# Layer 0 of a gated cross-attention stack: the maximum-only score halves dealt out one by one, GpSimd's side work held back, and layer 1's head weights in two halves

## The chip, the cores and the metric

The kernel runs on one core of one Trainium2 chip. The metric is the device time of that core in microseconds (us). The kernel before takes 1620.23 us (median of 3 runs, 1620.19 to 1627.7).

## The reference

Two layers run over 16 tiles (batch entries) of 100 tokens with 256 features; the context of each tile has 361 rows. Each layer is a cross-attention with 16 heads of 16 features, then a mixture of experts, each added to the residual `x` through a `tanh` gate. Cut to what matters here:

```
# layer 0: softmax over the context (the usual axis), then wo, norm, dense ff, norm
scores = einsum('bhtd,bhsd->bhts', Q, K) * scale
attn   = softmax(scores, axis=-1)
ctx    = einsum('bhts,bhsd->bhtd', attn, V);  x = layer_norm(tgt + ctx @ wo + bo)
# layer 1: softmax over the HEADS (axis=1), then values and Wo
energy = einsum('bhqd,bhkd->bhqk', Qh, Kh) * scale
attn   = softmax(energy, axis=1)
out    = einsum('bhqk,bhkd->bhqd', attn, Vh)
```

Between the two come the experts of layer 0 (8 experts, top 2) and after layer 1's attention those of layer 1 (16 experts, top 4); the change does not touch them.

## The kernel before, in words

The program is written by hand: each engine has its own stream of instructions, in the order in which the Python code emits them, and waits on semaphores counted. No scheduler moves anything.

**Layer 0, attention, one tile per turn of a loop.** TensorE's turn for tile b (`attn0` in the tensor block, line 1503) does two things at once. It computes the transposed scores of tile b in six *rounds* (`s_round`, h = 0 to 5): each round puts the running maximum and the scores of two of four row groups into PSUM banks 4 and 5 (`b_half`, `b_head`, lines 1435 and 1442), and ScalarE's `exp0` (line 588) reads them out. It also computes plain scores of tile b+1, only so that VectorE can take their maxima: eight *maximum-only halves* a = 0 to 7 (`a_half`, `a_head`, line 1421), even ones into PSUM banks 0 and 1, odd ones into 2 and 3. `a_half` for half a waits until VectorE has reduced half a-2 (`mx_done`, reductions at line 848). After the eighth reduction VectorE splits the maxima into three bf16 parts (`max_parts`, lines 857 to 860, four short instructions, each waiting for the one before), and TensorE's next turn transposes them (`max_transpose`, line 1469); VectorE spreads them over rows (`max_rows`, line 865), and only then may round 0 start. Before, halves 0 and 1 stand together at the head (`a_round`), and round h carries half h+2.

Around the rounds stand the projections of the next tile's keys and values (`k_proj` 1337, `v_proj` 1348), the value product of the same tile (`values0` 1483), the transposes of the tile before (`c_transpose` 1492, `at_transpose` 1499) and its output projection (`wo_proj` 1356). VectorE's turn (`attn0`, line 889) interleaves the maxima, `c_norm` (874, 875; it raises `norm_done0`), `v_evac0` (819), and `wo_add0` (881, 885, 776).

GpSimd has a side loop over b (line 464): `blockdiag` (357) builds the queries of tile b as soon as the scores of tile b-2 are done, at the end of TensorE's turn b-2, and then, without another wait on the attention, its side work: `bias_step` (418 to 424) for b = 2 to 5, `scale` (434 to 442) for b = 6, 10, 14, and `norm1_apply` (449, 453, 454) for b = 7, 11, 15.

**Layer 1, attention.** Each tile is worked in three chunks of context rows (121, 121, 119). VectorE's turn for a chunk: maximum over heads (1222), subtraction for two banks (1229), then `head_sum` of the chunk before: three folding additions (1200 to 1202), a last one (1203) and the reciprocal (1206). GpSimd's `head_weights` (495) multiplies that chunk's exponentials by the reciprocal, in place, and TensorE's `values1` (1791) uses them; after chunk 1 GpSimd also does a `blockdiag`.

Of the kernel before, what the change touches and what calls it, by code (L numbers as in the profile page):

```python
# [12 lines left out]
ALU = mybir.AluOpType  # L13
# [8 lines left out]
NT, TQ, D = 16, 100, 256  # L22
# [3 lines left out]
H, HD = 16, 16  # L26
# [3 lines left out]
QUAD = 4  # L30
# [49 lines left out]
def build(nc, a, out):  # L80
    with ExitStack() as ctx:
# [251 lines left out]
        def _(pool):  # L333
# [130 lines left out]
            for b in range(2, NT):  # L464
                blockdiag(0, b, b % 2, True)
                if b == 2:
                    pool.wait_ge(sem("in_br"), 16 * 18)
                if b in (2, 3, 4, 5):
                    bias_step(b - 2)
                if b % QUAD == 2 and b > 2:  # L470
                    scale((b - 6) // QUAD, NT)
                if b % QUAD == 3 and b > 3:
                    norm1_apply((b - 7) // QUAD)
# [16 lines left out]
            def head_weights(b, par, wait, more):  # L490
                for ch, (k0, kn) in enumerate(KCH):
                    pool.wait_ge(sem("rcp_done1"), 3 * b + ch + 1)
                    e = EH[ch][0:kn].rearrange("p a (h t) -> p (a h) t", h=QUAD)
                    r = SMH[0:kn, ch, :].rearrange("p (a t) -> p a t", a=1)
                    nc.gpsimd.tensor_tensor(e, e, r.to_broadcast([kn, H, TQ]), ALU.mult).then_inc(sem("p_done1"), 1)  # L495
                    if ch == 1 and more:
                        blockdiag(1, b + 2, par, wait)
# [18 lines left out]
        def _(act):  # L516
# [66 lines left out]
            def exp0(b, h):  # L583

                k, rp = h // 2, 1 - h % 2
                kn = KCH[k][1]
                act.wait_ge(sem("s_done0"), 6 * b + h + 1)
                nc.scalar.activation(E0T[k][0:kn, 2 * rp:2 * rp + 2, :], PS[0:kn, 4:6, 0:N4],  # L588
                                     ACT.Exp).then_inc(sem("exp_done"), 1)
# [181 lines left out]
        def _(dve):  # L771
# [117 lines left out]
            def attn0(b, par, first, last, ch):  # L889

                max_rows(b)
                if not last:
                    a_max(b + 1, 0)
                    a_max(b + 1, 1)
                    a_max(b + 1, 2)
                if not first:
                    c_norm(b - 1, ch)
                if not last:
                    a_max(b + 1, 3)
                    v_evac0(b + 1, 1 - par, 0, 7, 0, 1)  # L900
                    v_evac0(b + 1, 1 - par, 1, 7, D, 1)
                    a_max(b + 1, 4)
                    a_max(b + 1, 5)
                if not first:
                    wo_add0(b - 1, 1 - par)
                if not last:
                    a_max(b + 1, 6)
                    v_evac0(b + 1, 1 - par, 2, 7)
                    a_max(b + 1, 7)
                    max_parts(b + 1, ch)  # L910
# [284 lines left out]
            def head_sum(b, c):  # L1195
# [9 lines left out]
                dve.wait_ge(sem("hsum_done1"), 3 * b + c + 1)  # L1205
                nc.vector.reciprocal(SMH[0:kn, c, :], SMH[0:kn, c, :]).then_inc(sem("rcp_done1"), 1)  # L1206

# [99 lines left out]
        def _(pe):  # L1307
# [117 lines left out]
            def b_half(b, par, h, first):  # L1425

                if h == 0:
                    pe.wait_ge(sem("nm_ready"), b + 1)
                if h or not first:
                    pe.wait_ge(sem("exp_done"), 6 * b + h)  # L1430
                k0, kn = KCH[h // 2]
                for i in range(2):
                    r = 2 * (1 - h % 2) + i
                    rows = slice(32 * r, 32 * r + 32)
                    mm(PS[0:kn, 4 + i, 0:N4], ONB[rows, 0:kn], NMB[rows], start=True, stop=False)  # L1435

            def b_head(par, h, c, i):

                k0, kn = KCH[h // 2]
                r = 2 * (1 - h % 2) + i  # L1440
                rows = slice(32 * r, 32 * r + 32)
# [5 lines left out]
            def s_round(b, par, h, first, last):  # L1447

                if not last:
                    a_half(b + 1, h + 2)  # L1450
                b_half(b, par, h, first)
                for i in range(2):
                    if not last:
                        a_head(1 - par, h + 2, i)
                    b_head(par, h, 0, i)
                for i in range(2):
                    b_head(par, h, 1, i)

            def a_round(t, par, a, wait=True):

                for x in (a, a + 1):
                    a_half(t, x, wait or x > 1)
                    for i in range(2):
                        a_head(par, x, i)

# [37 lines left out]
            def attn0(b, par, first, k_next, ctw):  # L1503
# [3 lines left out]
                max_transpose(b)  # L1507
                a_round(b + 1, 1 - par, 0)
                s_round(b, par, 0, first, False)
                k_proj(0, 1 - par, 1)  # L1510
                if not first:
                    c_transpose(b - 1)
                s_round(b, par, 1, first, False)
# [15 lines left out]
                v_proj(0, 1 - par, 2, 7)  # L1529
                s_round(b, par, 5, first, False)  # L1530
                if k_next:
                    pe.wait_ge(sem(f"in_ct{par}"), ctw)
# [248 lines left out]
            def values1(b, par, c):  # L1781
                k0, kn = KCH[c]
                pe.wait_ge(sem("p_done1"), 3 * b + c + 1)
                if c == 0:
# [164 lines left out]
```

## Time and profile before

| what | value |
|---|---|
| median of 3 runs | 1620.23 us |
| profiled execution, its own time | 1625.4 us |
| its span, first to last instruction | 1623.6 us |
| TensorE busy | 1357.9 us, 84% of the span |
| VectorE busy | 887.2 us, 55% |
| ScalarE busy | 467.9 us, 29% |
| GpSimd busy | 523.1 us, 32% |
| mean granted TensorE clock | 0.917 |
| layer 0 attention loop | about 43 to 335 us |
| layer 1 attention loop | about 926 to 1260 us |

The page gives the busy share of each engine, the share of the span in 40 slices, the chain of work that ended last, and groups of instructions with the idle time before them. A clock of 1.00 is the full granted TensorE clock (2.4 GHz), 0.5 the lower level (1.2 GHz).

### The profile page before, as it was taken

How to read it: one execution, taken by the hardware profiler on the slowest of the kernel's cores; microseconds unless marked ns; L12 is line 12 of the kernel's file. 1: busy time of each engine (PE TensorE's matmuls, PEld its weight loads, DVE VectorE, ACT ScalarE, POOL GpSimd, SP SyncE). 2: the span in 40 equal slices, each digit the busy share in tenths (PEclk: the TensorE clock that was granted, in tenths of full speed). 3: DMA queues.
4: the chain of work that ended last, by engine and by line, in shares of the span. 5: the costliest groups of instructions: out<-in, count | busy, mean ns of one | idle time of the engine just before them, and what ended most of it. 6: DMA issues, size and time to landing. Idle time of an engine off the chain costs nothing.

```text
span 1623.6 us, 26384 instructions
## 1 busy us (share of the span) xinstructions
PE 1357.9 (84%) x9414; PEld 839.2 (52%) x9415; DVE 887.2 (55%) x1736; ACT 467.9 (29%) x949; POOL 523.1 (32%) x424
## 2 busy tenths in 40 slices
PE   7879999999965999999995789999997417999970
PEld 3556666666652555555553455555554414666640
DVE  5566666626653000000003699999998595555536
ACT  2323333331201222222221333333332112444430
POOL 4131213300002111111111156656665234555540
PEclk9989999999977999999997899999997557999995
DMA  9100000003062000000003500000000501222236
GB/s 287 37 19 18 18 18 27 10 2 127 15 235 70 23 26 23 23 26 23 23 20 110 193 19 18 18 18 18 18 9 1 199 0 49 78 78 78 78 77 187
DMA packets 62537, 93.93 MB, mean 58 GB/s; under 512 B 6688, under 2 KB 43496, under 8 KB 62496
## 3 DMA queue, kind: packets, MB, share of 16 engines
q1 hardware_dynamic: 53184, 67.94, 13.3%
q0 software_dynamic: 9312, 25.44, 5.2%
q8 instruction: 26, 0.43, 0.1%
q14 instruction: 15, 0.12, 0.0%
HBM read 75.72 MB, written 17.63 MB: 57 GB/s over the span
## 4 chain that ended last, share of the span: by engine, by line
PE 67%; DVE 16%; issue 8%; ACT 3%; POOL 3%; DMA 2%; SPq 2%; DVEq 0%; POOLq 0%; ACTq 0%
PE PS L1686 7%; PE PS L1698 7%; PE PS L1847 7%; PE PS L1727 7%; PE PS L1348 4%; DVE head_max L1222 4%; PE PS L1776 3%; PE PS L1337 3%; PE PS L1583 3%; PE PS L1421 3%; PE PS L1442 2%; PE PS L1483 2%; PE PS L1571 2%; PE PS L1767 2%; PE PS L1435 2%
## 5 line engine op out<-in xcount | busy, mean ns | idle before, releaser
L495 POOL TENSOR_TENSOR arena<-arena,head_sum 121x1600 f32<-121x1600 f32 (+1 forms) x48 | 171.3, 3568 | 150.4 <-DVE head_sum L1206 150.4
L366 POOL DMA_INDIRECT work<-tokens,token_of_row x97 | 94.2, 971 | 270.3 <-PE PS L1673 257.5
L1135 DVE TENSOR_TENSOR work<-work,PS 128x512 f32<-128x512 f32 x32 | 22.0, 688 | 233.9 <-PE PS L1698 233.9
L373 POOL DMA_INDIRECT pairs_y<-work,pair_of_row x97 | 95.7, 987 | 142.8 <-ACT work L675 141.9
L848 DVE TENSOR_REDUCE neg_max<-PS 100x2 f32<-100x722 f32 x128 | 114.9, 908 | 48.3 <-PE PS L1421 46.2
L1686 PE MATMUL PS<-arena,work 128*128 x516 | 130.5, 385 | 0.0
L1847 PE MATMUL PS<-arena,work 128*128 x260 | 124.0, 599 | 0.0
L1698 PE MATMUL PS<-arena,work 128*128 x256 | 122.0, 598 | 0.0
L1337 PE MATMUL PS<-arena 128*128 128x361 f32 x256 | 101.1, 532 | 19.3 <-DMA arena<-in_ctx_t 10.9
L357 POOL TENSOR_TENSOR arena<-arena,consts 128x200 f32<-128x200 f32 x64 | 45.2, 727 | 221.7 <-PE PS L1442 221.2
L1727 PE MATMUL PS<-arena,work 128*128 x256 | 115.1, 592 | 0.0
L1421 PE MATMUL PS<-arena 32*100 32x361 f32 x512 | 100.1, 521 | 1.1 <-issue 0.7
L718 ACT ACTIVATE arena<-PS 121x800 f32<-121x800 f32 (+1 forms) x48 | 40.2, 837 | 207.5 <-PE PS L1776 207.5
L1348 PE MATMUL PS<-arena 128*121 128x256 f32 (+1 forms) x384 | 99.3, 390 | 0.0
L1686 PEld LDWEIGHTS PS<-arena,work 128*128 128x128 f32 x516 | 90.1, 189 | 10.7 <-issue 0.3
L1222 DVE TENSOR_REDUCE head_max<-PS 121x100 f32<-121x1600 f32 (+1 forms) x48 | 85.6, 1783 | 17.2 <-PE PS L1767 17.2
L1767 PE MATMUL PS<-arena 32*121 32x200 f32 (+1 forms) x768 | 75.7, 373 | 19.8 <-ACT arena L718 19.1
L1776 PE MATMUL PS<-head_max,arena 121*121 121x400 f32 (+1 forms) x192 | 78.9, 534 | 13.9 <-DVE head_max L1222 13.2
L1442 PE MATMUL PS<-arena 32*121 32x200 f32 (+1 forms) x768 | 83.4, 336 | 0.0
L588 ACT ACTIVATE work<-PS 121x800 f32<-121x800 f32 (+1 forms) x64 | 53.6, 837 | 93.5 <-PE PS L1442 93.5
L1280 DVE TENSOR_SCALAR work<-PS 128x256 f32<-128x256 f32 x65 | 27.6, 424 | 95.5 <-PE PS L1847 95.5
L669 ACT ACTIVATE work<-PS 128x256 f32<-128x256 f32 x97 | 37.0, 382 | 144.6 <-PE PS L1673 144.6
(241 smaller groups left out, 2508.8 us busy)
## 6 DMA issues: line engine op xcount, KB each, us to landing
arena<-in_L_ffn_w SPq DMA_DIRECT2D x40, 512.0 KB, 8.7
arena<-in_ctx_t SPq DMA_DIRECT2D x32, 361.0 KB, 3.0
arena<-in_L_ffn_wg SPq DMA_DIRECT2D x8, 1024.0 KB, 8.3
arena<-pairs_y SPq DMA_DIRECT2D x8, 800.0 KB
arena<-in_L_ffn_w SPq DMA_DIRECT2D x16, 256.0 KB, 8.9
tokens<-arena SPq DMA_DIRECT2D x8, 400.0 KB
work<-pairs_y SPq DMA_DIRECT2D x16, 200.0 KB
arena<-in_L_xattn_w SPq DMA_DIRECT2D x2, 1024.0 KB, 11.8
```

The lines of the kernel that those rows point to most:

```text
L495: nc.gpsimd.tensor_tensor(e, e, r.to_broadcast([kn, H, TQ]), ALU.mult).then_inc(sem("p_done1"), 1)
L848: nc.vector.tensor_reduce(NMX4[0:TQ, 2 * (a % 2):2 * (a % 2) + 2, a // 2], PS[0:TQ, 2 * (a % 2):2 * (a % 2) + 2, 0:NK], axis=AX.X, op=ALU. ...
L1222: nc.vector.tensor_reduce(MXH[0:kn], s4.rearrange("p a h t -> p t a h"), axis=AX.XY, op=ALU.max).then_inc(sem("hmax_done1"), 1)
L1337: ins = mm(PS[:, bank or (7 if l == 0 else 6 + m), 0:NK], WK[:, k, m * P:(m + 1) * P], CT[par][:, k, :], start=(k == 0), stop=(k == KD - 1))
L1348: ins = mm(ps, CT[par][:, k, k0:k0 + kn], WV[:, k, :], start=(k == 0 and l == 0), stop=(k == KD - 1))
L1421: ins = mm(PS[0:TQ, r, 0:NK], QB[par][rows, c, j, :], KT[par][rows, c, :], start=True, stop=True)
L1442: ins = mm(PS[0:kn, 4 + i, c * 2 * TQ:(c + 1) * 2 * TQ], KT[par][rows, c, k0:k0 + kn], QB[par][rows, c].rearrange("p j t -> p (j t)"), sta ...
L1686: ins = mm(PS[:, 3, 0:D], wk(3072 + k * P, P), row(off + o3 + k * D, D), start=False, stop=(k == nk - 1))
L1698: ins = mm(PS[:, m, :], wk(512 + par * D + k * P, P), row(off + m * 1024 + k * F0, F0), start=False, stop=(k == KD - 1))
L1727: ins = mm(PS[:, 2, :], wk(2048 + k * P, P), row(off + 2048 + k * F0, F0), start=False, stop=(k == 3))
L1776: ins = mm(PS[0:kn, bk, 0:N4].rearrange("p (h t) -> p h t", h=QUAD), NEG[0:kn, 0:kn], MXH[0:kn].unsqueeze(1).to_broadcast([kn, QUAD, TQ]), ...
L1847: ins = mm(PS[:, par, :], wk(512 + par * D + k * P, P), row(off + k * 512, 512), start=False, stop=(k == KD - 1))
```

## The change

In layer 0 the eight halves stand one at the head of the turn (`a_alone` 0), one in each round (round h carries half h+1), and one behind round 5 (`a_alone` 7). `c_transpose` of the tile before moves from behind round 0's `k_proj` to behind the lone half 0. The row groups of the rounds are mirrored, so that the half and the scores of a round still lie on different row groups. VectorE's order follows. GpSimd's side work gets a wait on `norm_done0`. In layer 1 the reciprocal and the product of `head_weights` are done in two halves of 50 tokens.

```diff
@@ GpSimd's side loop
                 if b == 2:
                     pool.wait_ge(sem("in_br"), 16 * 18)
+                if b < 6 or b % QUAD > 1:
+                    pool.wait_ge(sem("norm_done0"), b - 1)
                 if b in (2, 3, 4, 5):
                     bias_step(b - 2)
@@ head_weights
-                    pool.wait_ge(sem("rcp_done1"), 3 * b + ch + 1)
-                    e = EH[ch][0:kn].rearrange("p a (h t) -> p (a h) t", h=QUAD)
-                    r = SMH[0:kn, ch, :].rearrange("p (a t) -> p a t", a=1)
-                    nc.gpsimd.tensor_tensor(e, e, r.to_broadcast([kn, H, TQ]), ALU.mult).then_inc(sem("p_done1"), 1)
+                    for i in range(2):
+                        pool.wait_ge(sem("rcp_done1"), 6 * b + 2 * ch + i + 1)
+                        t = slice(i * TQ // 2, (i + 1) * TQ // 2)
+                        e = EH[ch][0:kn].rearrange("p a (h t) -> p (a h) t", h=QUAD)[:, :, t]
+                        r = SMH[0:kn, ch, t].rearrange("p (a t) -> p a t", a=1)
+                        nc.gpsimd.tensor_tensor(e, e, r.to_broadcast([kn, H, TQ // 2]), ALU.mult).then_inc(
+                            sem("p_done1"), 1)
@@ VectorE, attn0
                     a_max(b + 1, 0)
                     a_max(b + 1, 1)
-                    a_max(b + 1, 2)
                 if not first:
                     c_norm(b - 1, ch)
                 if not last:
-                    a_max(b + 1, 3)
+                    a_max(b + 1, 2)
                     v_evac0(b + 1, 1 - par, 0, 7, 0, 1)
                     v_evac0(b + 1, 1 - par, 1, 7, D, 1)
+                    a_max(b + 1, 3)
                     a_max(b + 1, 4)
-                    a_max(b + 1, 5)
                 if not first:
                     wo_add0(b - 1, 1 - par)
                 if not last:
+                    a_max(b + 1, 5)
+                    v_evac0(b + 1, 1 - par, 2, 7)
                     a_max(b + 1, 6)
-                    v_evac0(b + 1, 1 - par, 2, 7)
                     a_max(b + 1, 7)
@@ VectorE, head_sum of layer 1
-                nc.vector.reciprocal(SMH[0:kn, c, :], SMH[0:kn, c, :]).then_inc(sem("rcp_done1"), 1)
+                for i in range(2):
+                    s = SMH[0:kn, c, i * TQ // 2:(i + 1) * TQ // 2]
+                    nc.vector.reciprocal(s, s).then_inc(sem("rcp_done1"), 1)
@@ TensorE, s_round, a_round -> a_alone, attn0 (b_half and b_head: r = 2 * (h % 2) + i; exp0: rp = h % 2)
                 if not last:
-                    a_half(b + 1, h + 2)
+                    a_half(b + 1, h + 1)
...
-            def a_round(t, par, a, wait=True):
-
-                for x in (a, a + 1):
-                    a_half(t, x, wait or x > 1)
-                    for i in range(2):
-                        a_head(par, x, i)
+            def a_alone(t, par, a, wait=True):
+
+                a_half(t, a, wait)
+                for i in range(2):
+                    a_head(par, a, i)
...
                 max_transpose(b)
-                a_round(b + 1, 1 - par, 0)
+                a_alone(b + 1, 1 - par, 0)
+                if not first:
+                    c_transpose(b - 1)
                 s_round(b, par, 0, first, False)
                 k_proj(0, 1 - par, 1)
-                if not first:
-                    c_transpose(b - 1)
...
                 s_round(b, par, 5, first, False)
+                a_alone(b + 1, 1 - par, 7)
                 if k_next:
@@ TensorE, values1
-                pe.wait_ge(sem("p_done1"), 3 * b + c + 1)
+                pe.wait_ge(sem("p_done1"), 6 * b + 2 * c + 2)
```

TensorE, from the last scores of one turn to the head of the next, before (119x200 are the scores of round 5, 100x361 x2 is one maximum-only half, 128x361 `k_proj`, 32x100 `values0`, 128x100 `max_transpose`, 100x128 `c_transpose`):

```order
L1442 MATMUL PS<-arena 119x200 x3
L1532 ISA
L1533 ISA
L1337 MATMUL PS<-arena 128x361 x2
L1473 REGISTER_ALU
L1483 MATMUL PS<-work,arena 32x100 x16
L1469 MATMUL PS<-arena 128x100
L1409 ISA
L1415 ISA
L1421 MATMUL PS<-arena 100x361 x4
L1415 REGISTER_ALU
L1430 REGISTER_ALU
```

The same place now, from behind round 5:

```order
L1422 REGISTER_ALU
L1428 MATMUL PS<-arena 100x361 x2
L1539 ISA
L1540 ISA
L1344 MATMUL PS<-arena 128x361 x2
L1479 REGISTER_ALU
L1489 MATMUL PS<-work,arena 32x100 x16
L1475 MATMUL PS<-arena 128x100
L1416 ISA
L1422 ISA
L1428 MATMUL PS<-arena 100x361 x2
L1498 MATMUL PS<-consts,arena 100x128 x4
```

The pair of halves at the head became one half, the other stands behind round 5, and `c_transpose` stands ahead of round 0.

GpSimd, the side loop of layer 0 at b = 2, with the waits of each instruction (357 is `blockdiag`, 418 to 420 the first bias step):

```order
 L357 TENSOR_TENSOR arena<-arena,consts 128x200 [waits s_done0,q_evac0]
 L357 TENSOR_TENSOR arena<-arena,consts 128x200
-L418 CAST bias_rows<-arena 96x1792 [waits qb_done0,in_br]
+L418 CAST bias_rows<-arena 96x1792 [waits qb_done0,norm_done0,in_br]
 L419 TENSOR_TENSOR arena<-arena,bias_rows 96x1792 [waits pool_chain]
 L420 CAST bias_rows<-arena 32x1792 [waits pool_chain]
```

Nothing changes place here: the bias step stays behind `blockdiag` and gets one more wait.

GpSimd, layer 1, the products of a turn, the first of them shown as it is now (499 is now the line of the product):

```order
-L492 REGISTER_ALU
-L495 TENSOR_TENSOR arena<-arena,head_sum 119x1600
-L492 REGISTER_ALU
-L495 TENSOR_TENSOR arena<-arena,head_sum 121x1600
-L492 REGISTER_ALU
-L495 TENSOR_TENSOR arena<-arena,head_sum 121x1600
+L495 REGISTER_ALU
+L499 TENSOR_TENSOR arena<-arena,head_sum 119x16x50
+L495 REGISTER_ALU
+L499 TENSOR_TENSOR arena<-arena,head_sum 119x16x50
```

Each product over 1600 elements became two over 16 rows of 50.

## Rows read from the trace of the kernel before

**Rows 1.** Busy time by stretch: start:end, length, busy us, PEclk, DMA share, GB/s.
```profile
88.57:112.23 23.66, 20.91 (x220) 13.60 (x220) 13.72 (x21) 6.99 (x10) 5.14 (x6) 0.80 0.07 18
209.21:227.29 18.08, 17.00 (x223) 11.48 (x219) 11.70 (x21) 6.99 (x10) 1.81 (x6) 1.00 0.07 20
1107.41:1127.93 20.52, 18.56 (x199) 11.28 (x188) 19.67 (x27) 7.03 (x15) 12.40 (x5) 1.00 0.06 18
```
**Rows 2.** Timeline of TensorE, `max_transpose`: start, length, what, [idle before <-releaser].
```profile
64.21 0.22 PE L1469 MATMUL PS<-arena 100*128 100x100 bf16 x1 [1.06 <-DVE arena L860]
88.57 0.27 PE L1469 MATMUL PS<-arena 100*128 100x100 bf16 x1 [4.44 <-DVE arena L860]
112.23 0.22 PE L1469 MATMUL PS<-arena 100*128 100x100 bf16 x1 [1.65 <-DVE arena L860]
133.80 0.22 PE L1469 MATMUL PS<-arena 100*128 100x100 bf16 x1 [1.64 <-DVE arena L860]
154.97 0.22 PE L1469 MATMUL PS<-arena 100*128 100x100 bf16 x1
...
317.69 0.22 PE L1469 MATMUL PS<-arena 100*128 100x100 bf16 x1
335.39 0.20 PE L1469 MATMUL PS<-arena 100*128 100x100 bf16 x1
```
**Rows 3.** Timeline of VectorE and GpSimd, second bias step.
```profile
84.87 3.59 POOL L423 TENSOR_TENSOR arena<-arena,bias_rows 32x1792 f32<-32x1792 f32 x1
85.08 3.43 DVE L860 TENSOR_TENSOR arena<-arena 100x16 bf16<-100x16 f32 x1
```
**Rows 4.** Timeline of TensorE, an undisturbed tile: `values0`, the pair, round 0, `k_proj`.
```profile
208.39 0.89 PE L1483 MATMUL PS<-work,arena 119*32 119x100 f32 x32
...
209.36 0.87 PE L1421 MATMUL PS<-arena 32*100 32x361 f32 x8
211.31 0.38 PE L1435 MATMUL PS<-arena 32*121 32x400 bf16 x2 [1.08 <-DVE neg_max L848]
...
212.29 1.48 PE L1337 MATMUL PS<-arena 128*128 128x361 f32 x4
```
**Rows 5.** Timeline of TensorE ahead of the loop: one half alone, then a projection.
```profile
38.79 0.85 PE L1421 MATMUL PS<-arena 32*100 32x361 f32 x4
39.58 1.61 PE L1387 MATMUL PS<-arena 128*128 128x400 f32 x4
```
**Rows 6.** Timeline of VectorE at a tile's end: last maximum, last part.
```profile
224.99 0.91 DVE L848 TENSOR_REDUCE neg_max<-PS 100x2 f32<-100x722 f32 x1 [0.39 <-PE PS L1421]
...
226.74 0.20 DVE L860 TENSOR_TENSOR arena<-arena 100x16 bf16<-100x16 f32 x1
```
**Rows 7.** Timeline: VectorE's residual addition; GpSimd's `norm1_apply`, first and last row.
```profile
221.90 0.43 DVE L885 TENSOR_TENSOR arena<-arena,tmp_row 100x256 f32 x1 [0.16 <-DVE tmp_row L881]
...
244.29 4.85 POOL L449 TENSOR_SCALAR arena<-arena,mean_var,rstd 100x256 f32<-100x256 f32 x4
...
251.66 2.35 POOL L454 TENSOR_TENSOR arena<-arena 100x1024 f32<-100x1024 f32 x1
```
**Rows 8.** Timeline of VectorE and GpSimd, one chunk of layer 1.
```profile
1114.70 0.78 DVE L1206 RECIPROCAL head_sum<-head_sum 119x100 f32<-119x100 f32 x1
...
1115.56 3.56 POOL L495 TENSOR_TENSOR arena<-arena,head_sum 119x1600 f32<-119x1600 f32 x1 [2.02 <-DVE head_sum L1206]
...
1118.26 1.72 DVE L1200 TENSOR_TENSOR work<-arena 121x800 f32<-121x800 f32 x1
```
**Rows 9.** Instructions of one line: ns min/median/max, first and last start, forms.
```profile
L1200 DVE TENSOR_TENSOR work<-arena x48: 981/1732/2502, 935.0 to 1254.1; 121x800 f32<-121x800 f32 x32, 119x800 f32<-119x800 f32 x16
L874 DVE RECIPROCAL arena<-PS x16: 257/258/259, 71.0 to 357.7; 100x16 f32<-100x16 f32 x16
L357 POOL TENSOR_TENSOR arena<-arena,consts x64: 512/522/1365, 17.9 to 1214.5; 128x200 f32<-128x200 f32 x64
L399 POOL TENSOR_TENSOR arena<-arena,consts x4: 3972/4003/5123, 1327.0 to 1338.8; 100x1040 bf16<-100x1040 bf16 x4
L399 POOL TENSOR_TENSOR work<-work,consts x2: 3096/3126/3157, 493.5 to 496.6; 100x512 bf16<-100x512 bf16 x2
```

More of the change, by code:

```diff
@@ L583, in exp0 @@
             def exp0(b, h):
-                k, rp = h // 2, 1 - h % 2
+                k, rp = h // 2, h % 2
                 kn = KCH[k][1]
@@ L1432, in b_half @@
                 for i in range(2):
-                    r = 2 * (1 - h % 2) + i
+                    r = 2 * (h % 2) + i
                     rows = slice(32 * r, 32 * r + 32)
@@ L1439, in b_head @@
                 k0, kn = KCH[h // 2]
-                r = 2 * (1 - h % 2) + i
+                r = 2 * (h % 2) + i
                 rows = slice(32 * r, 32 * r + 32)
@@ L1453, in s_round @@
                     if not last:
-                        a_head(1 - par, h + 2, i)
+                        a_head(1 - par, h + 1, i)
                     b_head(par, h, 0, i)
```

## The prediction, made before the changed kernel ran

> **What bounds the kernel now.** I read the clock and busy time by stretch first, then one tile of each attention loop in the timeline, then the waits in those two loops. The reader should see three things. In layer 0 an undisturbed tile lasts 18.08 us and TensorE is busy 17.00 us of it at full clock [rows 1]; its one large gap is at the head, where round 0 waits 1.08 us for a VectorE maximum [rows 4]. The four tiles from 64.21 to 154.97 are longer: 90.76 us where four undisturbed ones take 72.32 [rows 2]. They begin behind waits of 1.06, 4.44, 1.65 and 1.64 us for `max_parts`. In layer 1 VectorE is the bound: busy 19.67 of 20.52 us [rows 1].
>
> **A lock that both layers share.** VectorE's last part of the maximum, 100x16 elements, lasts 3.43 us from 85.08; GpSimd's bias step began a 3.59 us subtraction at 84.87 [rows 3]. One ends at 88.51, the other at 88.46: VectorE stood still until GpSimd was through. In layer 1 `head_sum`'s first addition takes 0.98 us at its shortest, 1.73 in the median [rows 9]. In the chunk shown it starts at 1118.26, GpSimd's product ends at 1119.12, and the addition at 1119.98, 0.86 later [rows 8]. The maximum and the subtraction, whose large operand is in PSUM, are not held up by the product beside them. So who holds the path matters, and for how long after the other asks. The Trainium skill, "SBUF — State Buffer", section "Who interferes with whom", says it so: a VectorE instruction with two SBUF inputs and a GpSimd instruction that reads SBUF exclude one another, and the first to start keeps the path for its whole length. The trace agrees (3.43 us for a 16-element row), and the rule also speaks against one part of this change, below.
>
> **Part 1, halves dealt out, steady tile.** The pair starts at 209.36 and round 0 at 211.31: 1.95 us. A half alone takes as long as the pair: 0.85 us, and the next matmul starts 0.79 after it [rows 5], against 0.87 for two halves on four row groups [rows 4]. So the pair's work is 0.79 and the wait 1.16. Now the head is one half (0.79), then `c_transpose`, which is only moved (it costs the same behind `k_proj`) and covers the wait for `max_rows`; round 0 needs no new maximum. Gain 1.16, price 0.79 for the second lone half behind round 5: 0.37 a tile.
> What is late next is the end of the tile. A maximum starts 0.90 after its half. From the start of half 7 VectorE thus needs 0.90, then the 1.95 from the last maximum to the last part (224.99 to 226.94 [rows 6]), in sum 2.85 and 0.06 to wake TensorE. TensorE in this time has half 7 (0.79), `k_proj` (1.4) and `values0` (0.83), 3.02 (starts, so lengths less overlap) [rows 4]. The wait stays away by 0.11 us only. The end of maximum 6 (round start + 0.92 + 0.91) falls before half 7's result. The other halves have their maximum two halves back done a round early. A steady tile is 17.71.
>
> **Part 2, the side work held back.** It now starts behind `c_norm` instead of beside `max_parts`. From `max_transpose` on: 0.15, half 0 0.79, `c_transpose` some 0.45, so round 0 at 1.4 (2.10 before [rows 4]); maximum 1 starts 0.92 after it and takes 0.91 [rows 6], `c_norm` some 0.8 (estimate from its 0.26 reciprocal [rows 9] and an addition of 256 elements like the 0.43 one [rows 7]): 4.0 us into the tile. A long bias step takes 1.67 + 3.6 + 1.67 us and ends near 11.2; `blockdiag` queued behind it is asked for at 14.7. VectorE's work there (maxima, `v_evac0`) reads PSUM; its first two-SBUF instruction is the residual addition, at 221.90 - 209.21 = 12.69 before [rows 7], 11.5 now, 1.15 earlier as all in mid-tile. So the bias steps hit nothing. The four tiles lose their waits (the 1.06 before 64.21 belongs to the tile before). Of their 18.44 us surplus, 4.44 + 1.65 + 1.64 = 7.73 are waits, and 10.7 is matmuls at the lower clock behind them: the stretch 88.57 to 112.23 shows 0.80 where undisturbed tiles show 1.00 [rows 1]. If waits of over 1 us no longer follow one another, the clock has no cause to fall. I take 1 us of residue: 90.76 - 4 x 17.71 - 1 = 18.9. The bounds are 9.2 (7.73 + 4 x 0.37, clock loss stays) and 19.9.
> First tile: 1.16 - 0.79 + 1.06 = 1.4.
> Here the rule speaks against the change. `norm1_apply` lasts 9.7 us (244.29 to 254.01 [rows 7]) and now runs from 4.0 to 13.8, its last addition (2.35 us) from 11.4. VectorE asks for the residual addition at 11.5. Who is first wins. If GpSimd is, the addition ends at 14.0 instead of 12.0, maximum 5 at 15.5, half 7 waits for it (0.8), and the parts come 1.0 late. Three tiles have this work (two among the nine, one the last). The margin is 0.1 us, GpSimd's way; I take 3.0, bounds 0 and 3.6.
> Nine tiles from 154.97 to 317.69: 9 x 0.37 = 3.3, less 2.0, is 1.3. The last (17.70 [rows 2]) already ends on the parts, without `k_proj` as cover: 0.1 less 1.0, -0.9. Layer 0: 1.4 + 18.9 + 1.3 - 0.9 = 20.7, bounds 10 and 25.
>
> **Part 3, layer 1.** A reciprocal of 100 takes 0.78 [rows 8], of 16 elements 0.26 [rows 9]; linear, 50 take 0.47. Two, overlapped by some 0.08, are 0.07 dearer for VectorE. GpSimd starts 0.08 after the first: 0.55 after the reciprocals begin, where it was 0.86. The half product is not in the trace. Between 200 elements in 0.52 and 1600 in 3.56 [rows 9, 8], 800 take 1.82; two 3.64, against 3.56. By the bounds: 3.56 (splitting is free) and, from the bf16 rows (16 rows of 65 in 4.00, 16 rows of 32 in 3.13, so 1.65 ns an element and 2.3 us that don't shrink), 3.56 - 800 x 1.65 ns = 2.24 each, 4.48. Those ran beside VectorE's own two-SBUF work, and 1024 elements in four rows take 2.35 [rows 7], the same 2.2 ns an element as 16 rows of 100: I take 3.64. GpSimd's end comes at 0.55 + 3.64 = 4.19 instead of 4.42, and the addition that waits for it 0.23 earlier. It asks at 3.56 + 0.07, still too early, so it gets all of the 0.23. About 30 of 48 chunks are so held (the median row). The others (behind a `blockdiag`, or unheld) gain 0.1 or lose 0.07 to 0.25, in sum -0.6. Layer 1: 30 x 0.23 - 0.6 = 6.3. Values and scores have over 1 us of slack there. Bounds: +9 (3.56), -29 (4.48 on all 48), and +6.3 - 30 x 0.31 = -3 if the reciprocals hold GpSimd off until both are done.
>
> **Sum.** 20.7 + 6.3 = 27.0. The profiled execution took 1625.4 us (span 1623.6), 5.2 over the median of the runs, 1620.23; it would become 1598.4, and the median 1593.2. As an unprofiled run may have less clock loss to give back, I forecast 1595.
>
> **Rivals.**
> A. The waits go but the clock stays low in the first tiles. For it: the first `k_proj` of the loop runs behind pauses that remain. Against: nine tiles with a 1.08 wait each run at full clock. Gain 20.7 - 8.7 + 6.3 = 18: 1602.
> B. Layer 1 gains nothing or loses 3 us because the two reciprocals keep GpSimd off, or the second costs more than 0.07. For it: both only read SBUF, and no row has them beside GpSimd. Against: one input each. Gain 17 to 21: 1602.
> C. Slower: a half product pays per row, 2.24 us. Then each chunk's addition ends 4.48 + 0.55 - 4.42 = 0.61 later, 48 times 29 us, on VectorE, which is the bound. 1620.2 - 20.7 + 29 = 1629. It decides from 4.2 to 4.3 us for two halves on (20.7 / 48 = 0.43 above 3.87, where the addition ends as before). For it the bf16 rows, against it the 2.35 us row.
> D. The change trades one wait for another: VectorE's parts come later than `values0`, with only 0.11 us in hand. At 0.3 us late a tile, layer 0's steady gain is gone: 1599. Part of the forecast's own range.
>
> **Numbers.** Forecast with D 0.67; A 0.13, B 0.12, C 0.04, any mixture that leaves the time within the noise 0.04. About 0.5% (8 us, below 1612 and above 1628) is what a measurement of this kernel tells from no change. Faster by more than that: forecast, and nearly all of A and B, 0.90; same 0.07; slower 0.03. The range goes from 1586 (all clock loss gone, the tie won, products at 3.56) to 1608 (A and B together).
>
> **What would show it.** Right: `max_transpose` every 17.7 us from the second tile on, no wait on line 860's successor in the first five; clock near 1.00 from 64 to 155 us; round 0 without a wait on a maximum; a last `norm1_apply` addition under the residual addition in three tiles of 18.7; a half product near 1.83 us, `head_sum`'s first addition near 1.45. Wrong: half products over 2.1 us, or the low clock in those tiles without waits, or a tile over 18.1.

## The result, and the profile after

The changed kernel takes 1597.8 us (median of 4 runs, 1594.0 to 1601.6) where the kernel before, run beside it, took 1621.5: a ratio of 0.985, interval 0.981 to 0.989. A second measurement in six runs gave 1597.2 us and 0.985 (0.982 to 0.987). The profiled execution took 1594.04 us, its span 1592.2 at a mean clock of 0.927, where before it was 1623.6 at 0.917. TensorE is busy 1350.2 us (85%), VectorE 875.4 (55%), GpSimd 531.5 (33%).

Where the time went, by the starts of `max_transpose` and of layer 1's 48 head maxima, in the trace of before, of after, and of a second trace of after:

| stretch, us | before | after | after, second trace |
|---|---|---|---|
| to the first `max_transpose` | 43.2 | 44.6 | 43.9 |
| to the last one (15 tiles) | 292.2 | 267.5 | 267.5 |
| to the first head maximum | 591.0 | 590.8 | 592.7 |
| to the last head maximum | 319.8 | 313.9 | 316.4 |
| to the end | 377.4 | 375.4 | 376.4 |
| span | 1623.6 | 1592.2 | 1596.9 |

Layer 0's loop gave 24.7 us, twice the same. Layer 1's gave 5.9 in one trace and 3.4 in the other. Outside the two loops the trace of before has 1011.6 us, those of after 1010.8 and 1013.0, and the experiments below, but for number 8, between 1005.5 and 1013.2: executions scatter there by some us, whatever the change. The trace of before stands 3.9 us above the median of its runs, that of after 3.7 below; together these are the difference between the 31.4 us of the spans and the 24 of the medians.

The busy time by stretch of the changed kernel (start:end, length, busy us of TensorE, its weight loads, VectorE, ScalarE, GpSimd, granted clock, DMA share, GB/s), for the first three tiles, the seventh, and one tile of layer 1:

```profile
44.58:62.25 17.67, 15.79 (x211) 10.87 (x209) 9.60 (x16) 6.71 (x9) 1.00 (x2) 1.00 0.24 47
62.25:79.91 17.66, 17.66 (x223) 11.71 (x220) 11.46 (x21) 6.99 (x10) 7.93 (x5) 1.00 0.08 23
79.91:97.57 17.66, 17.66 (x223) 11.71 (x220) 11.45 (x21) 6.99 (x10) 7.93 (x5) 1.00 0.08 24
...
150.55:169.13 18.58, 17.91 (x224) 11.65 (x220) 13.29 (x21) 6.99 (x10) 10.59 (x8) 1.00 0.07 20
...
1075.04:1095.22 20.18, 18.35 (x195) 11.26 (x189) 19.24 (x30) 7.03 (x15) 13.01 (x8) 1.00 0.06 18
```

Against [rows 1], read three columns. A steady tile has 17.66 us busy of 17.66: no pause of TensorE is left in this view, where it had 17.00 of 18.08. The clock is 1.00 from the first tile on. And where GpSimd is busy longest, 10.59 us, VectorE's busy time grows from 11.45 to 13.29 for the same 21 instructions: it stands still somewhere. The layer 1 tile is 20.18 us where one of before was 20.52.

The timeline of TensorE in the changed kernel, from the end of one steady tile into the next, then the end of that tile with VectorE beside it (start, length, what):

```profile
203.62 0.89 PE L1489 MATMUL PS<-work,arena 119*32 119x100 f32 x32
204.45 0.22 PE L1475 MATMUL PS<-arena 100*128 100x100 bf16 x1
204.59 0.85 PE L1428 MATMUL PS<-arena 32*100 32x361 f32 x4
205.38 0.64 PE L1498 MATMUL PS<-consts,arena 128*100 128x128 f32 x4
205.95 0.38 PE L1442 MATMUL PS<-arena 32*121 32x400 bf16 x2
...
206.94 1.48 PE L1344 MATMUL PS<-arena 128*128 128x361 f32 x4
...
219.17 0.77 PE L1428 MATMUL PS<-arena 32*100 32x361 f32 x4
219.20 1.73 DVE L853 TENSOR_REDUCE neg_max<-PS 100x2 f32<-100x722 f32 x2 [0.39 <-PE PS L1428]
219.87 1.48 PE L1344 MATMUL PS<-arena 128*128 128x361 f32 x4
...
221.28 0.89 PE L1489 MATMUL PS<-work,arena 119*32 119x100 f32 x32
...
221.61 0.19 DVE L865 TENSOR_TENSOR arena<-arena 100x16 bf16<-100x16 f32 x1
222.11 0.22 PE L1475 MATMUL PS<-arena 100*128 100x100 bf16 x1
```

Where [rows 4] had a gap of 1.08 us in front of round 0, round 0 (line 1442) now follows `c_transpose` without a bracket, 1.36 us after the lone half. At the end the last part is finished at 221.80, 0.31 before `max_transpose` starts, so nothing waits there either.

GpSimd's bias step and `c_norm` in the changed kernel:

```profile
83.45 0.42 DVE L880 TENSOR_TENSOR arena<-PS,arena 100x256 f32<-100x256 f32 x1
83.94 1.67 POOL L422 CAST bias_rows<-arena 32x1792 bf16<-32x1792 f32 x1 [5.64 <-DVE arena L880]
85.69 3.59 POOL L423 TENSOR_TENSOR arena<-arena,bias_rows 32x1792 f32<-32x1792 f32 x1
```

The subtraction of [rows 3] is as long as it was, 3.59 us, but runs in the middle of the turn, beside maxima that read PSUM. The three tiles with a `norm1_apply` collide instead, as here at its last addition:

```profile
162.01 2.36 POOL L454 TENSOR_TENSOR arena<-arena 100x1024 f32<-100x1024 f32 x1
162.21 2.45 DVE L890 TENSOR_TENSOR arena<-arena,tmp_row 100x256 f32 x1 [0.16 <-DVE tmp_row L886]
164.81 0.43 DVE L781 BATCH_NORM_STATS2 bn_stats<-arena  x1 [0.15 <-DVE arena L890]
165.16 0.89 DVE L853 TENSOR_REDUCE neg_max<-PS 100x2 f32<-100x722 f32 x1
...
166.10 0.85 PE L1428 MATMUL PS<-arena 32*100 32x361 f32 x4 [0.67 <-DVE neg_max L853]
```

GpSimd was first by 0.20 us, the residual addition took 2.45 us instead of 0.43 [rows 7], maximum 5 came late, and half 7 waited 0.67 us for it. The tile lasts 18.58. In the other two such tiles the residual addition takes 2.43 and 2.56 us.

Layer 1, one chunk of the changed kernel:

```profile
1075.04 0.79 DVE L1213 RECIPROCAL head_sum<-head_sum 121x50 f32<-121x50 f32 x2
1075.58 3.76 POOL L499 TENSOR_TENSOR arena<-arena,head_sum 121x800 f32<-121x800 f32 x2 [2.73 <-DVE head_sum L1213]
1077.54 1.05 DVE L1236 TENSOR_TENSOR arena<-PS,head_max 119x400 f32<-119x400 f32 x2
1078.51 1.67 DVE L1205 TENSOR_TENSOR work<-arena 121x800 f32<-121x800 f32 x1
```

GpSimd starts 0.54 us after the reciprocals, and is through 4.30 after them, where it was 4.42 [rows 8]; the first addition ends 0.84 later.

### The profile page after: what moved, and what is told of

The parts are those of the page before. It is cut to its first block, busy times and chain, and to the rows that moved or that the text cites. A ratio compares the mean times of both kernels' runs of the same rounds, so it can differ in the third digit from the quotient of the medians.

```text
span 1592.2 us, 26558 instructions
## 1 busy us (share of the span) xinstructions
PE 1350.2 (85%) x9414; PEld 836.3 (53%) x9415; DVE 875.4 (55%) x1784; ACT 468.3 (29%) x949; POOL 531.5 (33%) x472
## 4 chain that ended last, share of the span: by engine, by line
PE 60%; DVE 23%; issue 9%; POOL 3%; DMA 2%; SPq 1%; ACT 1%; DVEq 0%; POOLq 0%; ACTq 0%
PE PS L1693 7%; PE PS L1705 7%; PE PS L1854 7%; PE PS L1734 7%; DVE head_max L1229 5%; DVE work L1205 4%; PE PS L1428 3%; PE PS L1344 3%; PE PS L1590 3%; PE PS L1355 3%; PE PS L1578 2%; PE PS L1489 2%; PE PS L1449 2%; DVE work L1206 2%; DVE arena L1236 2%
## 5 line engine op out<-in xcount | busy, mean ns | idle before, releaser
L499 POOL TENSOR_TENSOR arena<-arena,head_sum 121x800 f32<-121x800 f32 (+1 forms) x96 | 181.2, 1909 | 135.4 <-DVE head_sum L1213 135.4
L366 POOL DMA_INDIRECT work<-tokens,token_of_row x97 | 94.3, 972 | 268.8 <-PE PS L1680 256.0
L1428 PE MATMUL PS<-arena 32*100 32x361 f32 x512 | 107.9, 500 | 2.4 <-DVE neg_max L853 1.8
L1344 PE MATMUL PS<-arena 128*128 128x361 f32 x256 | 94.2, 503 | 18.5 <-DMA arena<-in_ctx_t 9.7
L1774 PE MATMUL PS<-arena 32*121 32x200 f32 (+1 forms) x768 | 73.6, 365 | 20.4 <-ACT arena L723 19.7
L1449 PE MATMUL PS<-arena 32*121 32x200 f32 (+1 forms) x768 | 81.3, 330 | 0.0
```

The costliest lines, as they stand in the source:

```text
L499: nc.gpsimd.tensor_tensor(e, e, r.to_broadcast([kn, H, TQ // 2]), ALU.mult).then_inc(sem("p_done1"), 1)
L1344: ins = mm(PS[:, bank or (7 if l == 0 else 6 + m), 0:NK], WK[:, k, m * P:(m + 1) * P], CT[par][:, k, :], start=(k == 0), stop=(k == KD - 1))
L1428: ins = mm(PS[0:TQ, r, 0:NK], QB[par][rows, c, j, :], KT[par][rows, c, :], start=True, stop=True)
L1449: ins = mm(PS[0:kn, 4 + i, c * 2 * TQ:(c + 1) * 2 * TQ], KT[par][rows, c, k0:k0 + kn], QB[par][rows, c].rearrange("p j t -> p (j t)"), sta ...
```

## The experiments

Each is a kernel on one core, compared with the kernel before on the same chip. Theory: in layer 0 two things must come together, side work out of the way of `max_parts` and the halves dealt out, and in layer 1 the gain is the earlier start of GpSimd's product. The rivals are those of the prediction.

**1. The wait alone.** The kernel before, with only

```diff
+                if b < 6 or b % QUAD > 1:
+                    pool.wait_ge(sem("norm_done0"), b - 1)
```

> The kernel before with nothing but GpSimd's new wait on norm_done0; pair at the head and whole products of layer 1 stay. Theory (lock, and a clock that falls behind it): the waits of 1.06, 4.44, 1.65 and 1.64 us ahead of max_transpose go, and the clock loss of 10.7 us in the first tiles goes with them, although the 1.08 us wait of every tile on a maximum stays. All 15 tiles come to about 18.1 us; the residual addition now comes at 12.7 us into a tile, before norm1_apply's last addition starts (13.2), so no tile of 18.6. Gain 17 to 21 us: about 1601. Rival (the low clock has another cause, start-up or the 1.08 us waits): only the 8.8 us of waits go, tiles 1 to 4 stay at 19 to 22 us, clock in them 0.8 to 0.9: about 1612. Rival (dealt-out halves did the work): under 5 us.

Measured: 1604.8 us, ratio 0.989 (0.988 to 0.991): 17.7 us, where 17 to 21 were expected. The fifteen tiles take 271.0 us; the first 18.27, the last 17.71, the others near 18.08. A stretch as long as a tile, in the place of the formerly slow ones:

```profile
79.24:97.32 18.08, 17.00 (x230) 11.49 (x223) 11.80 (x22) 6.99 (x11) 7.92 (x5) 1.00 0.08 24
```

The 1.08 us pause before round 0 is still in it, and the clock is 1.00. So in the second to the fifth tile the clock's fall came with the waits on `max_parts`, as assumed, and the loop is 21.2 us shorter, where the whole change made it 24.7 shorter. Rival A (the clock stays low without the waits) falls.

The first tile is a case apart. Its first `k_proj` in the trace of before, and in this kernel:

```profile
47.09 2.77 PE L1337 MATMUL PS<-arena 128*128 128x361 f32 x4
47.05 1.48 PE L1339 MATMUL PS<-arena 128*128 128x361 f32 x4
```

Before, the clock was at the lower level there (0.50 from 47.10 to 49.90), ahead of every wait on `max_parts`. TensorE had paused for 0.66 and 0.99 us; in this kernel it pauses as long (0.65 and 0.99) and keeps its clock. The new wait cannot be the reason, as GpSimd was idle in the trace of before for the 30.51 us up to 61.07. Of the 2.7 us that the first tile gained, 1.06 were the wait on the parts; the other 1.7 are not shown to be the new wait's, which leaves it 19.5 of the 21.2. In experiment 3, with the old order, the clock falls at this place too. In none of the ten traces with the halves dealt out does it fall there, and the pause of 0.99 is gone. That the new order guards the first tile is likely, but not shown.

**2. The order alone.** The kernel before with halves, `c_transpose` and VectorE's order as changed, without the wait and without the split of layer 1:

```diff
-                a_round(b + 1, 1 - par, 0)
+                a_alone(b + 1, 1 - par, 0)
...
+                a_alone(b + 1, 1 - par, 7)
```

> Halves dealt out, TensorE's and VectorE's new order and c_transpose moved, but without GpSimd's wait on norm_done0 and with whole products and whole reciprocals in layer 1. Theory: undisturbed tiles at 17.66 us, 0.42 less than 18.08; the bias steps still stand beside max_parts, so the first tiles keep waits of 1 to 4.5 us on the parts, with low clock behind some. The cover at a tile's end is thinner (0.11 us instead of 0.35), so the waits may be 0.2 to 1 us longer each. No tile of 18.6 with norm1_apply. Gain 3 to 9 us: about 1615. Rival (the 1.16 us wait at the head was what let the clock fall, so the order alone also removes the clock loss): tiles 1 to 4 lose most of 10.7 us too: 1605.

Measured: 1624.0 us, ratio 1.000 (0.999 to 1.001, 10 runs). I had expected a gain, and there is none. Late tiles do last 17.57 to 17.85 us, but the early ones got longer by what the late ones won: the fifteen take 292.0 us where before they took 292.2. The second early tile of this kernel, by stretch and in the timeline:

```profile
69.19:95.11 25.92, 20.28 (x219) 13.07 (x220) 17.35 (x21) 6.99 (x10) 7.95 (x5) 0.83 0.06 16
```
```profile
87.91 1.67 POOL L422 CAST bias_rows<-arena 32x1792 bf16<-32x1792 f32 x1
88.31 1.31 DVE L857 CAST arena<-neg_max 100x16 bf16<-100x16 f32 x1
...
89.66 3.61 POOL L423 TENSOR_TENSOR arena<-arena,bias_rows 32x1792 f32<-32x1792 f32 x1
89.87 3.44 DVE L859 CAST arena<-arena 100x16 bf16<-100x16 f32 x1
93.33 1.67 POOL L424 CAST bias_rows<-arena 32x1792 bf16<-32x1792 f32 x1
93.35 1.70 DVE L860 TENSOR_TENSOR arena<-arena 100x16 bf16<-100x16 f32 x1
...
95.11 0.27 PE L1468 MATMUL PS<-arena 100*128 100x100 bf16 x1 [5.58 <-DVE arena L860]
```

With half 7 behind round 5 the parts come later after the scores that release GpSimd. So three parts now meet a GpSimd instruction, one after the other: 1.31, 3.44 and 1.70 us for 16 elements each. Before, two did, the last of [rows 3] and this one:

```profile
83.12 1.67 POOL L422 CAST bias_rows<-arena 32x1792 bf16<-32x1792 f32 x1
83.14 1.69 DVE L858 TENSOR_TENSOR arena<-neg_max,arena 100x16 f32<-100x16 f32 x1
```

TensorE waits 5.65 and 5.58 us at the ends of the first two tiles, where the longest wait was 4.44 [rows 2]. The order is worth something, 3.5 us, only on top of the wait (271.0 to 267.5).

**3. The split of layer 1 alone**, in the kernel before.

```diff
-                nc.vector.reciprocal(SMH[0:kn, c, :], SMH[0:kn, c, :]).then_inc(sem("rcp_done1"), 1)
+                for i in range(2):
+                    s = SMH[0:kn, c, i * TQ // 2:(i + 1) * TQ // 2]
+                    nc.vector.reciprocal(s, s).then_inc(sem("rcp_done1"), 1)
```

(and the product of `head_weights` in the same two halves)

> The kernel before with the reciprocal and the product of layer 1 in two halves, layer 0 untouched. Theory: layer 0 as before, period of a layer 1 tile 20.18 us instead of 20.52, because GpSimd's product ends 0.15 us earlier and VectorE's waiting addition with it; gain 4 to 6 us: about 1616. Rival (the gain of layer 1 comes from other timing, as the earlier end of layer 0): no change of the period, 1621.

Measured: 1617.6 us, ratio 0.996 (0.9945 to 0.9978), 10 runs: 6.3 us, where 4 to 6 were expected. The head maxima of layer 1 span 313.9 us, as in the first trace of the changed kernel, against 319.8. Rival B (layer 1 gains nothing or loses) falls: the interval does not reach 1.

**4. GpSimd's last addition yields.** The changed kernel, with a wait ahead of `norm1_apply`'s second addition until the residual addition of the tile is done:

```diff
+                pool.wait_ge(sem("wo_added0"), (q + 1) * QUAD + 2)
```

> The changed kernel, with one more wait on GpSimd: norm1_apply's second addition (line 454) waits until VectorE's residual addition of the same turn is done (wo_added0). Theory: the addition that was held 2.4 us runs in 0.43, half 7 and the parts are in time, and the tiles of 18.58, 18.55 and 18.36 come to 17.66, 17.66 and about 17.6: 2.5 us less than the changed kernel. GpSimd's last addition ends 14.4 us into the tile, before blockdiag is asked for at 14.7. Rival (these tiles are long because GpSimd's work itself is long, or the next blockdiag comes late): the tiles stay at 18.3 or more.

Measured: 1593.5 us, ratio 0.984 (0.980 to 0.987). The tile that lasted 18.58 us, in this kernel, and the collision's place in it:

```profile
150.06:167.72 17.66, 17.66 (x223) 11.71 (x220) 11.45 (x21) 6.99 (x10) 10.57 (x8) 1.00 0.07 21
```
```profile
161.72 0.42 DVE L891 TENSOR_TENSOR arena<-arena,tmp_row 100x256 f32 x1 [0.16 <-DVE tmp_row L887]
162.29 2.35 POOL L455 TENSOR_TENSOR arena<-arena 100x1024 f32<-100x1024 f32 x1 [0.86 <-DVE arena L891]
```

The addition is 0.42 us again, GpSimd loses 0.86 us that nobody misses, and VectorE's busy time is back at 11.45. The fifteen tiles take 264.9 us, 2.6 less: that is the price of the three collisions (0.92, 0.89 and 0.79). By the medians alone, with intervals that overlap, 2.6 us would not be told.

**5. Reciprocals in halves, product whole.** The changed kernel with the old product, waiting for both reciprocals.

```diff
-                    for i in range(2):
-                        pool.wait_ge(sem("rcp_done1"), 6 * b + 2 * ch + i + 1)
+                    pool.wait_ge(sem("rcp_done1"), 6 * b + 2 * ch + 2)
...
```

> The changed kernel, with the reciprocal still in two halves but the product of layer 1 whole again, waiting for both. Theory: the two reciprocals cost VectorE 0.01 us more than one (0.79 against 0.78 in the two traces); GpSimd starts as late as in the kernel before, so the gain of layer 1 is gone: a tile there takes 20.5 us instead of 20.18, 5 us more than the changed kernel. Rival (the gain comes from the two reciprocals, or from two shorter products giving VectorE a gap): with the first the tile stays at 20.2.

Measured: 1603.3 us, ratio 0.987 (0.984 to 0.990), 5.5 us over the changed kernel by the medians and 3.7 by the ratios, where 5 were expected. Its head maxima span 321.3 us, and the first addition is as long as before. Instructions of one line in this kernel (ns min/median/max, first and last start):

```profile
L497 POOL TENSOR_TENSOR arena<-arena,head_sum x48: 3552/3570/3582, 915.8 to 1237.9; 121x1600 f32<-121x1600 f32 x32, 119x1600 f32<-119x1600 f32 x16
```

The second reciprocal costs next to nothing, and without GpSimd's early start it brings nothing. The gain is the start.

**6. An uneven cut.** If the start is the gain, a shorter first piece starts GpSimd earlier still. The changed kernel, cut at 24 tokens instead of 50, in the reciprocal and in the product:

```diff
-                    s = SMH[0:kn, c, i * TQ // 2:(i + 1) * TQ // 2]
+                    s = SMH[0:kn, c, (0, 24)[i]:(24, TQ)[i]]
...
```

> The changed kernel with the two parts of layer 1's reciprocal and product cut at 24 tokens instead of 50. Theory (what counts is when GpSimd's last product ends, and that is its start plus 3.76 us): the reciprocal of 24 takes about 0.29 us, linear between 0.25 for 16 and 0.44 for 50, so GpSimd starts 0.15 to 0.17 us earlier, and VectorE's held addition ends as much earlier in some 30 chunks: 20.18 becomes about 19.85 a tile, 4 to 5 us less than the changed kernel. Rival (the small first product costs more than its share, or the second product must wait for the second reciprocal): no gain or a loss of 0.1 us a chunk.

Measured: 1589.3 us, ratio 0.979 (0.977 to 0.981). I had expected 4 to 5 us under the changed kernel; it is 8.5 by the medians, 9.6 by the ratios, and 5.9 or 8.4 by the head maxima (308.0 us). A chunk of this kernel:

```profile
1093.70 0.79 DVE L1213 RECIPROCAL head_sum<-head_sum 121x24 f32<-121x24 f32 x2
1094.08 3.71 POOL L499 TENSOR_TENSOR arena<-arena,head_sum 121x384 f32<-121x384 f32 x2 [2.58 <-DVE head_sum L1213]
...
1097.18 1.46 DVE L1205 TENSOR_TENSOR work<-arena 121x800 f32<-121x800 f32 x1
```

GpSimd starts 0.38 us after the reciprocals (0.54 at 50) and its pair takes 3.71: through 4.09 after them. The addition ends 0.20 earlier than at 50, counted from the reciprocals, and is 1.46 long where it was 1.67: more than the 0.15 to 0.17 of the expectation, as the pair is 0.05 shorter as well. All 48 first additions together take 62.7 us instead of 70.3.

**7. Both edits, measured twice.** The edits of 4 and 6 together.

> The changed kernel with both: norm1_apply's second addition waits for the residual addition (layer 0), and the cut of layer 1's parts at 24 tokens. Theory: the two gains lie in different loops and add up, 2.6 and 4 to 5 us: about 7 us less than the changed kernel, tiles of layer 0 at 17.66 throughout, tiles of layer 1 at 19.85.

Measured: 1586.5 us, ratio 0.978 (0.975 to 0.982). Once more, beside the changed kernel itself in the same series:

> norm1_apply's second addition yielding, and layer 1 cut at 24 tokens, once more beside the changed kernel: 7 to 11 us less than it. Rival (the first comparison was luck of the runs): under 5 us.

> The changed kernel once more, unchanged, to have it beside the two below on one chip. Its runs so far lie between 1594.0 and 1601.6; theory: the same again, about 1598, loops as in its trace (layer 0 tiles 17.66, three at 18.4 to 18.6; layer 1 tiles 20.2), and what differs from run to run lies outside the two loops.

Measured: 1584.3 us, ratio 0.978 (0.976 to 0.981), and the changed kernel 1597.2, 0.985 (0.982 to 0.987). Between the medians lie 13 us, between the ratios 0.0061 of 1621, or 9.9, where 7 to 11 were expected. Experiment 4 gave 2.6 by its trace, and the ratio of experiment 6 stands 0.0059 or 9.6 us under that of the changed kernel: 12.2 together, the same within the intervals. The two edits add up.

**8. The product almost gone.** The changed kernel with the product on one head of 16.

```diff
-                        e = EH[ch][0:kn].rearrange("p a (h t) -> p (a h) t", h=QUAD)[:, :, t]
+                        e = EH[ch][0:kn].rearrange("p a (h t) -> p (a h) t", h=QUAD)[:, 0:1, t]
...
```

> The changed kernel with the product of layer 1 cut to one head of 16 (the other 15 are left unscaled, so the output is not the reference's). Theory (the lock): head_sum's first addition is never held and takes 0.98 us in nearly all chunks instead of 1.6; a tile takes 20.18 - 2 x 0.65, about 18.9 us, until TensorE (18.35 busy of 20.18) becomes the bound: 15 to 20 us less. Rival (the addition is slow for its own reasons): it stays at 1.6 us, the time at the changed kernel's.

Measured: 1571.8 us, a single run, 26 under the changed kernel where 15 to 20 were expected. The first addition and the product in this kernel:

```profile
L1205 DVE TENSOR_TENSOR work<-arena x48: 975/980/985, 910.5 to 1207.3; 121x800 f32<-121x800 f32 x32, 119x800 f32<-119x800 f32 x16
L499 POOL TENSOR_TENSOR arena<-arena,head_sum x96: 289/292/301, 913.3 to 1210.5; 121x50 f32<-121x50 f32 x64, 119x50 f32<-119x50 f32 x32
```

All 48 additions take 0.98 us, where [rows 9] had 0.98 to 2.50: everything above 0.98 went with GpSimd's product. The head maxima span 299.0 us, 15 to 17 less than in the changed kernel; another 6 went behind the last of them (369.2 to the end, where it was 375.4). So of layer 1's 319.8 us some 21 hang on this product, and the change under study gives back 3 to 6 of them. The first and second additions alone fall by 30 us against the kernel before, so something else limits the loop by then.

**9. A cut at 12 tokens**, with the edit of 4.

> As the one before, cut at 12 tokens. Theory: the first reciprocal takes 0.23 us instead of 0.30, but its product of 192 elements (some 0.55 us) is over before the second reciprocal, which ends 0.79 us after the first began, so GpSimd waits for it and the second product, 1408 elements or some 3.15 us, ends at 0.87 + 3.15 = 4.0 us against 0.38 + 3.71 = 4.1 with the cut at 24: 0.0 to 0.1 us a chunk, under 3 us, not to be told from the cut at 24. Rival (every earlier start pays in full): 0.07 us x 30, 2 us less, the same size; so the period in the trace decides, not the time.

Measured: 1579.5 us, ratio 0.976 (0.973 to 0.978), 4.9 us under the cut at 24, with intervals that overlap. The first addition and the reciprocal in it, and the same for the changed kernel:

```profile
L1206 DVE TENSOR_TENSOR work<-arena x48: 980/1327/3395, 905.0 to 1207.1; 121x800 f32<-121x800 f32 x32, 119x800 f32<-119x800 f32 x16
L1214 DVE RECIPROCAL head_sum<-head_sum x96: 227/437/648, 907.3 to 1212.0; 121x12 f32<-121x12 f32 x32, 121x88 f32<-121x88 f32 x32, 119x12 f32<-119x12 f32 x16, 119x88 f32<-119x88 f32 x16
```
```profile
L1205 DVE TENSOR_TENSOR work<-arena x48: 980/1593/1814, 911.6 to 1224.1; 121x800 f32<-121x800 f32 x32, 119x800 f32<-119x800 f32 x16
L1213 DVE RECIPROCAL head_sum<-head_sum x96: 405/438/470, 913.9 to 1229.2; 121x50 f32<-121x50 f32 x64, 119x50 f32<-119x50 f32 x32
```

I had expected 0 to 3 us under the cut at 24. The median addition falls by 0.06 us from 1384 ns, which is 2.7 us over 48 chunks, in line with a start 0.31 instead of 0.38 after the reciprocals. The head maxima span 303.9 us against 308.1 (310.5 in the other trace of that kernel). The remaining 1.5 us of the 4.2 I cannot place, and two traces of one program differ by more (313.9 and 316.4). In the chunk of this kernel from 1095.43 on, GpSimd's pair is through 4.03 us after the reciprocals began; at 24 it was 4.09. It is the fastest kernel of the study: in the same series 18 us under the changed one by the medians, 14 by the ratios.

Layer 1 in one table (span of the 48 head maxima; sum of the 48 first and 48 second additions; median first addition):

| kernel | span, us | additions, us | first addition, ns |
|---|---|---|---|
| before | 319.8 | 105.0 | 1732 |
| layer 1 as before (experiments 1, 2) | 320.5, 321.6 | 104.1, 103.8 | 1733, 1731 |
| halved reciprocal, whole product | 321.3 | 104.5 | 1729 |
| changed | 313.9, 316.4 | 102.3, 100.6 | 1593, 1589 |
| layer 1 as changed (experiments 3, 4) | 313.9, 315.4 | 102.2, 101.6 | 1590, 1591 |
| cut at 24 (experiments 6, 7, 7 again) | 308.0, 310.5, 308.1 | 94.3, 92.1, 92.8 | 1390, 1390, 1384 |
| cut at 12 | 303.9 | 91.9 | 1327 |
| product on one head | 299.0 | 74.7 | 980 |

## Why the prediction was right, and where a step was off

The forecast of 1595 is 2 to 3 us under the two medians, 1597.8 and 1597.2. By the trace, with its scatter, 1598.4 was forecast and 1594.0 measured; the second profiled span is 1596.9. The mechanism held; five terms did not have their size.

- **Steady tile, 17.71.** Measured 17.66, the pause of 1.16 gone and the lone half 0.79 to 0.85. The end of the tile had more cover than the 0.11 us of the prediction: the parts are through 2.63 after the start of half 7, not 2.85, and TensorE's work there takes 2.94, not 3.02. Rival D did not come.
- **Four tiles, 18.9.** Measured 90.76 - 70.64 = 20.1 (62.25 to 132.89), the four after the first at 17.66 or 17.67. The 1 us of residue was a mis-sized term: it is 0, and the clock was at 1.00 in all of them. With the tile at 17.66 that is just over the prediction's upper bound of 19.9. Experiment 1 shows that the wait alone restores the clock in these tiles.
- **First tile, 1.4: the term that failed most.** It went from 21.00 to 17.67, 3.3 us. The prediction counted its 1.06 us wait and forgot that the same tile also ran at a lower clock. That clock fell ahead of the wait, so the mechanism of the prediction does not cover it (experiment 1). The trace of before had it:

```profile
43.21:64.21 21.00, 17.07 (x211) 10.85 (x209) 11.27 (x16) 7.21 (x10) 2.92 (x4) 0.92 0.20 43
```

- **Collisions, 3.0.** All three tiles have the collision, and in the one shown the tie fell GpSimd's way by 0.20 us where 0.1 was forecast; half 7 waited 0.67 for its maximum where 0.8 was. Together they cost 2.6 (experiment 4), in tiles of 18.58, 18.55 and 18.36. The nine tiles gained 1.9 for 1.3, the last lost 0.7 for 0.9. Here the Trainium skill, "SBUF — State Buffer", section "Who interferes with whom", spoke against the change, and the trace agrees: 2.45 us for an addition of 0.43, ending 0.29 us after GpSimd's.
- **Layer 1, 6.3.** Two terms were off, in opposite ways. The second reciprocal costs 0.01 us (0.79 for 0.78), not 0.07. Two half products take 3.76, not 3.64: the interpolation from the 200-element row was too flat at the small end. The runs give, for 50, 192, 384 and 800 elements and for 1600 in [rows 8], 0.29, 0.59, 0.99, 1.90 and 3.56 to 3.57 us, a line of 2.1 ns an element over some 0.19 us. So GpSimd is through 0.12 us earlier a chunk, not 0.23, and the median addition fell by 0.14, to 1.59 where I expected some 1.45: that step was wrong. All 48 first additions together fell from 74.6 to 70.3 us; 4.3 is what 30 chunks at 0.14 make, so the count of held chunks stands. The stretch as a whole gave more: three traces with the old product have 319.8, 320.5 and 321.6 us, four with the halves 313.9, 316.4, 313.9 and 315.4, and between the means lie 5.7. What came on top of the first additions is not placed. So layer 1 is near the forecast of 6.3, as it is in experiment 3 (6.3, interval 4 to 9), but with a gain in the held chunks that is smaller than forecast: the size is in part luck.
- **Rivals.** A fell by experiment 1, B by 3, C by the half product of 1.90 us against 2.24. A's price was also off by one: with the four tiles at the prediction's lower bound, 9.2 instead of 18.9, the gain is 9.7 less, not 8.7, which makes 1603. The prediction had also not asked what the new order does without the wait; experiment 2 shows that it is worth nothing there.

The near hit of 1595 is in part luck. By the traces the two loops gave about 30 us (24.7 and 5.7), 3 more than the 27.0 of the sum, and the unprofiled runs gave about 24; the two differences partly cancel. Why the runs gave less than the loops is open: the prediction's guess, that an unprofiled run has less clock loss to give back, was not tested.

## What to carry to other kernels

Where VectorE and GpSimd both work on SBUF, ask of each short VectorE instruction on the critical path which GpSimd instruction can be under way when it starts; one semaphore wait that moves GpSimd's side work beside VectorE's reads of PSUM was worth 18 us here by the runs (21.2 by the trace, of which 8.8 were waits [rows 2], 10.7 TensorE's clock behind them, and 1.7 the first tile's clock, which is not shown to be its doing). A reordering that lengthens the path up to such a point can be worth nothing until the collision is gone, so measure edits apart and together. And where one engine's result releases a long instruction that locks the first engine out, try an uneven cut of the producer: here a first piece of 24 or 12 tokens beat one of 50.

## What the runs showed that I had not expected

- The cost of the cut itself is small on both engines: two reciprocals take 0.79 us whatever the cut (50 and 50, 24 and 76, 12 and 88), against 0.78 for one, and a GpSimd product has some 0.19 us that does not shrink (0.29 us for 50 elements, 3.57 for 1600).
- Not every GpSimd instruction holds VectorE. In the kernel before, beside GpSimd's first step of `norm1_apply`, a product with a scalar per row, the parts run at full speed:

```profile
171.97 4.86 POOL L449 TENSOR_SCALAR arena<-arena,mean_var,rstd 100x256 f32<-100x256 f32 x4
172.05 0.19 DVE L858 TENSOR_TENSOR arena<-neg_max,arena 100x16 f32<-100x16 f32 x1
...
172.59 0.20 DVE L860 TENSOR_TENSOR arena<-arena 100x16 bf16<-100x16 f32 x1
```

An instruction with two inputs in SBUF (line 858) takes 0.19 us there, as it does in the other two tiles of this kind (from 244.38 and 316.69), and 1.69 beside a cast. By the rule that the prediction takes from the Trainium skill the two would exclude one another; these rows do not agree with it, and they decide. Why is open; no run here separates it.
- A VectorE cast with a single input in SBUF is held as well: 3.44 us for 100x16 in experiment 2, and it ends with GpSimd's subtraction (93.31 and 93.27).
